# One transformer block on one core: joint first pieces, narrow constants, matmuls on zeros, new engine orders

**Profiler page.** The page is one execution under the profiler, slowest core; times in us unless marked ns, Lnnn a source line. Parts: engine busy times, 40 slices in busy tenths (PEclk is TensorE's granted clock), DMA queues, the critical chain, the costliest instruction groups (busy, mean ns, idle before and its releaser), DMA issues.

```text
span 253.8 us, 5248 instructions
## 1 busy us (share of the span) xinstructions
PE 243.0 (96%) x2040; PEld 219.0 (86%) x2040; DVE 163.8 (65%) x385; ACT 148.1 (58%) x296; POOL 85.7 (34%) x92
## 2 busy tenths in 40 slices
...
GB/s 230 391 305 174 262 94 61 66 88 123 3 3 0 11 119 41 85 203 7 167 39 3 4 0 0 4 0 82 86 0 13 155 165 0 0 3 0 0 45 41
DMA packets 13208, 19.50 MB, mean 77 GB/s; under 512 B 1136, under 2 KB 8448, under 8 KB 13184
## 3 DMA queue, kind: packets, MB, share of 16 engines
...
...
## 4 chain that ended last, share of the span: by engine, by line
PE 87%; DMA 3%; DVE 3%; SPq 2%; POOL 2%; ACT 1%; issue 1%; POOLq 0%; DVEq 0%; ACTq 0%
PE psum L353 84%; DMA raw<-w 3%; POOL w1l L695 2%; ACT w1h L607 1%; PE psum L392 1%; SPq L306 1%; PE psum L440 1%; PE psum L418 1%; PE psum L414 1%; PE psum L458 1%; DVE nk L764 0%; DVE w1l L872 0%; DVE x2t_l L833 0%; POOL rstd L666 0%; ACT ps L588 0%
## 5 line engine op out<-in xcount | busy, mean ns | idle before, releaser
L617 ACT ACTIVATE hid_h<-psum,keep_sb 128x512 fp32r<-128x512 f32 (+1 forms) x80 | 48.5, 606 | 64.2 <-PE psum L353 59.2
L877 DVE TENSOR_TENSOR hid_l<-hid,hid_h 128x512 fp32r<-128x512 f32 (+1 forms) x80 | 50.0, 637 | 51.1 <-ACT hid L618 50.9
L353 PE MATMUL psum<-w2h,hid_h 128*128 128x256 f32 x256 | 73.3, 286 | 0.0
L353 PE MATMUL psum<-w2h,hid_l 128*128 128x256 f32 x256 | 72.4, 283 | 0.0
L353 PE MATMUL psum<-w2l,hid_h 128*128 128x256 f32 x256 | 72.4, 283 | 0.0
L353 PE MATMUL psum<-x2t_h,w1h 128*128 128x512 f32 (+1 forms) x160 | 57.3, 358 | 1.2 <-DVE x2t_l L833 1.2
L353 PE MATMUL psum<-x2t_l,w1h 128*128 128x512 f32 (+1 forms) x160 | 56.0, 350 | 0.0
L353 PE MATMUL psum<-x2t_h,w1l 128*128 128x512 f32 (+1 forms) x160 | 55.5, 347 | 0.0
L353 PEld LDWEIGHTS psum<-w2h,hid_h 128*128 128x128 f32 x256 | 48.9, 191 | 2.4
L353 PEld LDWEIGHTS psum<-w2l,hid_h 128*128 128x128 f32 x256 | 48.9, 191 | 1.7
L353 PEld LDWEIGHTS psum<-w2h,hid_l 128*128 128x128 f32 x256 | 48.9, 191 | 0.0
...
## 6 DMA issues: line engine op xcount, KB each, us to landing
raw<-w SPq DMA_DIRECT2D x48, 256.0 KB, 2.9
xt<-x_t SPq DMA_DIRECT2D x8, 384.0 KB, 5.2
out<-acc SPq DMA_DIRECT2D x8, 128.0 KB, 2.1
wtok_sb<-wtok_t SPq DMA_DIRECT2D x2, 384.0 KB, 4.2
...
keep_sb<-keep SPq DMA_DIRECT2D x1, 490.5 KB, 6.2
acc<-setup SPq DMA_DIRECT2D x1, 416.0 KB, 6.2
hid<-setup SPq DMA_DIRECT2D x1, 128.0 KB, 6.1
```

The lines of the kernel that those rows point to most:

```text
L353: return pe.matmul(o, a, b, start=first, stop=last, skip_group_check=not group)
L617: act.activation(hid_h[:, fc, 0:width], ps, ACT.Relu, bias=b1)
L877: dve.tensor_tensor(hid_l[:, fc, 0:width], hid[:, k % HR, 0:width], hid_h[:, fc, 0:width].bitcast(F32), ALU.subtract).then_inc(hidl_ready, 1)
```

**Timings so far.**

| what | value |
|---|---|
| median of three runs | 255.79 us (255.38 to 256.07) |
| the profiled execution's own time | 255.61 us |
| its span | 253.8 us |
| busy in the span: PE, VectorE, ScalarE, GpSimd | 243.0, 163.8, 148.1, 85.7 us |
| busy from 40 to 50 us: PE, VectorE, ScalarE | 8.82, 9.51, 8.12 us |
| token tile, load of one group | 384.0 KB |
| half of the patch weights | 384.0 KB |
| constants: `keep`, `setup` without the bias, bias, `value` | 490.5, 416.0, 128.0, 17.0 KB |
| one piece of expert weights | 256.0 KB |
| granted TensorE clock, every slice | 0.9 of full speed or more |

**Computes.**

```python
out = jnp.einsum('bnf,of->bno', p, W) + b + pos_emb          # f = 768, o = 256
# attention, per head of 16 columns; rms_norm with weights of length 16
q_c_norm = _rms_norm((xh @ W_DQ.T) @ W_UQ.T, q_norm_w)
q = concatenate([q_c_norm, q_c_norm @ W_QR.T])
kv = (xh @ W_DKV.T) @ W_UKV.T;  k_c, v_c = kv[..., :16], kv[..., 16:]
k = concatenate([_rms_norm(k_c, k_norm_w), xh @ W_KR.T])
out = (softmax(q @ k.T * scale + causal) @ v_c) @ W_O.T
# feed-forward, four experts, 256 -> 1024 -> 256
h = relu(einsum('bsd,edf->bsef', x, W1) + b1);  y = einsum('bsef,efd->bsed', h, W2) + b2
# each token adds up to four experts' y, weighted by u / i from a sigmoid gate
h = patches;  h = h + attn(layernorm(h));  h = h + ffn(layernorm(h))
```

**Patch.**

- The tokens of group 0 and the patch weights come as three joint pieces of 256 KB, each with two of the six chunks of both; `patch.0.c` waits only for its own piece. Tokens of group 4 are later loaded into the same tile.
- The constants are no longer sent repeated for every head: four of them are widened by one ScalarE copy (`wide`), the others are read broadcast. `keep` becomes 629 columns, of which the first 341 (170.5 KB) come early and 288 (144.0 KB) after the third token tile. Position rows and the bias come as one load of 256 KB; `setup` is gone.
- TensorE runs eight matmuls on zeros before its list.
- The order of the loads and the lists of all engines are new.

```diff
+WARM = 8
 SP_ORDER = """
-x.1-3 w.0-5 x.4 w.6-7 x.5 w.8 x.6 w.9 x.7 w.10-11 b2 w.12-47
+w.0-3 x.4 w.4-5 x.5 w.6-7 x.6 w.8-10 x.7 w.11 b2 w.12-47
 PE_ORDER = """
-patch.0.0-5 setup patch.1.0-1 setupv patch.1.2-5 hnt.0 patch.2.0-1 proj.0 patch.2.2 hnt.1 patch.2.3-4 proj.1
-patch.2.5 patch.3.0 keys.0 patch.3.1-5 scores.0 patch.4.0 keys.1 patch.4.1-5 probs.0 patch.5.0 hnt.2 patch.5.1-3
+patch.0.0-5 setup patch.1.0-1 setupv patch.1.2-5 hnt.0 patch.2.0-2 proj.0 patch.2.3-5 patch.3.0 hnt.1 patch.3.1-3
+proj.1 patch.3.4 keys.0 hnt.2 patch.3.5 patch.4.0-5 scores.0 keys.1 patch.5.0-4 scores.1 hnt.3 probs.0 patch.5.5
...
 ACT_ORDER = """
-hi.0.0-2 hnt.0 squares.0 hnt.1 root.0 squares.1 hi.0.3 hi.1.0 root.1 queries.0 values.1 hi.1.1-2 exp.0 queries.1
+hi.0.0-1 hnt.0 hi.0.2-3 squares.0 values.0 hnt.1 root.0 hi.1.0-2 squares.1 values.1 root.1 queries.0 hnt.2 hi.1.3
...
 DVE_ORDER = """
-position resid.0 stats.0 norm.0 setupv setupw resid.1 stats.1 norm.1 values.0 sums.0 normqk.0 values.1 sums.1
+position resid.0 stats.0 setupv norm.0 setupw resid.1 stats.1 values.0 norm.1 sums.0 resid.2 stats.2 normqk.0
...
 POOL_ORDER = """
-power.0 lo.0.0-2 power.1 values.0 lo.0.3 lo.1.0-1 power.2 lo.1.2 power.3-4 lo.1.3 power2.0-1 values.2-3 lo.3.0-3
+power.0 lo.0.0-1 power.1 lo.0.2-3 power.2 lo.1.0-3 power.3 lo.2.0-1 power.4 lo.2.2-3 lo.3.0 power2.0 power.5
...
+PIECES = KF // 2
+PIECE_W = 2 * P + 2 * D
-for _n, _w in (("pos", 256), ("wq", 256), ("wu", 256), ("b1", 32), ("bu", 1), ("ident", 128),
-               ("block", HC), ("par", 2), ("quad", 4), ("causal", T), ("eps", 1), ("power", 1), ("thresh", E), ("share", E * E)):
+for _n, _w in (("wdq", HD), ("wdkv", 2 * HD), ("wkr", HD), ("wuq", HD), ("wuk", 2 * HD), ("wqr", HD), ("wq", HD), ("wk", HD),
+               ("ident", 128), ("block", HC), ("par", 2), ("quad", 4), ("causal", T), ("eps", 1), ("power", 1),
+               ("bu", 1), ("thresh", E), ("share", E * E), ("wu", 256), ("b1", 32)):
...
+        def patches_t(g, c):
+            return head_sb[:, c // 2, (c % 2) * P:(c % 2 + 1) * P] if g % XR == 0 else xt[:, g % XR - 1, c, :]
+        def patch_weights(c):
+            return head_sb[:, c // 2, 2 * P + (c % 2) * D:2 * P + (c % 2 + 1) * D]
...
-            load_x(0)
-            sp.dma_start(wtok_sb[:, 0:KF // 2, :], wtok[:, 0:KF // 2, :]).then_inc(ld_wtok[0], 16)
-            sp.dma_start(wtok_sb[:, KF // 2:, :], wtok[:, KF // 2:, :]).then_inc(ld_wtok[1], 16)
-            sp.dma_start(keep_sb[:, :], keep).then_inc(ld_keep, 16)
-            sp.dma_start(setup_columns(*SETUP["bias"]), setup[:, slice(*SETUP["bias"])]).then_inc(ld_bias, 16)
-            sp.dma_start(value_columns(0, VALUE_W), value).then_inc(ld_setup, 16)
-            sp.dma_start(setup_columns(0, SETUP["bias"][0]), setup[:, 0:SETUP["bias"][0]]).then_inc(ld_setup, 16)
+            for i in range(PIECES):
+                sp.dma_start(head_sb[:, i, :], head[i]).then_inc(ld_piece[i], 16)
+            late = KEEP["wu"][0]
+            sp.dma_start(keep_sb[:, 0:late], keep[:, 0:late]).then_inc(ld_keep, 16)
+            sp.dma_start(value_columns(0, VALUE_W), value).then_inc(ld_value, 16)
+            sp.dma_start(first_columns(0, 2 * D), first).then_inc(ld_first, 16)
+            load_x(1)
+            load_x(2)
+            sp.dma_start(keep_sb[:, late:], keep[:, late:]).then_inc(ld_late, 16)
+            load_x(3)
...
             def setup_products():
-                pe.wait_ge(ld_keep, 16)
-                pe.wait_ge(ld_setup, 32)
+                pe.wait_ge(wide_ready, 1)
+                pe.wait_ge(ld_value, 16)
...
             def patch(g, c):
+                if g == 0 and c % 2 == 0:
+                    pe.wait_ge(ld_piece[c // 2], 16)
...
-                r = mm(patch_bank(g)[:, 0:D], xt[:, g % XR, c, :], wtok_sb[:, c, :], c == 0, c == KF - 1)
+                r = mm(patch_bank(g)[:, 0:D], patches_t(g, c), patch_weights(c), c == 0, c == KF - 1)
...
+            pe.wait_ge(scratch_ready, 1)
+            for _ in range(WARM):
+                mm(bank[1][:, 0:P], vt[:, 0, 0, :], vt[:, 0, 1, :], True, True)
...
             act.wait_ge(ld_keep, 16)
+            act.activation(hid[:, 2, :].rearrange("p (n h d) -> p n h d", n=4, h=HC),
+                           keep_sb[:, 0:4 * HD].rearrange("p (n d) -> p n d", n=4).unsqueeze(2).to_broadcast([P, 4, HC, HD]),
+                           ACT.Copy).then_inc(wide_ready, 1)
...
             def setup_position():
-                dve.wait_ge(ld_keep, 16)
-                dve.wait_ge(ld_bias, 16)
-                link(dve.tensor_tensor(kp("pos"), kp("pos"), st("bias"), ALU.add))
+                dve.wait_ge(ld_first, 16)
+                link(dve.tensor_tensor(pos[:, :], first_columns(0, D), first_columns(D, 2 * D), ALU.add))
...
+            dve.memset(vt[:, 0, :, :], 0.0).then_inc(scratch_ready, 1)
```

More of the change, by code:

```diff
@@ L53 @@
 SP_ORDER = """
-x.1-3 w.0-5 x.4 w.6-7 x.5 w.8 x.6 w.9 x.7 w.10-11 b2 w.12-47
+w.0-3 x.4 w.4-5 x.5 w.6-7 x.6 w.8-10 x.7 w.11 b2 w.12-47
 """
 PE_ORDER = """
-patch.0.0-5 setup patch.1.0-1 setupv patch.1.2-5 hnt.0 patch.2.0-1 proj.0 patch.2.2 hnt.1 patch.2.3-4 proj.1
-patch.2.5 patch.3.0 keys.0 patch.3.1-5 scores.0 patch.4.0 keys.1 patch.4.1-5 probs.0 patch.5.0 hnt.2 patch.5.1-3
-hnt.3 scores.1 context.0 patch.5.4-5 probs.1 patch.6.0-3 context.1 x2t.0 patch.6.4-5 patch.7.0-4 proj.2 x2t.1
-patch.7.5 up.0.0 proj.3 up.0.1-2 keys.2 up.0.3-4 hnt.4 scores.2 up.0.5-6 keys.3 up.0.7 down.0.0 up.1.0 down.0.1
@@ L61 @@
[L61 to L70, removed]
@@ L71 @@
-up.8.0 down.7.1 up.8.1 down.7.2 up.8.2 down.7.3 up.8.3 down.7.4 up.8.4 down.7.5 up.8.5 down.7.6 up.8.6 down.7.7
-up.8.7 down.8.0 up.9.0 down.8.1 up.9.1 down.8.2 up.9.2 down.8.3 up.9.3 down.8.4 up.9.4 down.8.5 up.9.5 down.8.6
-up.9.6 down.8.7 up.9.7 down.9.0-7
+patch.0.0-5 setup patch.1.0-1 setupv patch.1.2-5 hnt.0 patch.2.0-2 proj.0 patch.2.3-5 patch.3.0 hnt.1 patch.3.1-3
+proj.1 patch.3.4 keys.0 hnt.2 patch.3.5 patch.4.0-5 scores.0 keys.1 patch.5.0-4 scores.1 hnt.3 probs.0 patch.5.5
+patch.6.0-1 context.0 probs.1 patch.6.2-5 context.1 patch.7.0 proj.2 x2t.0 patch.7.1-5 x2t.1 proj.3 up.0.0-1 keys.2
@@ new lines @@
+up.0.2-3 scores.2 up.0.4 keys.3 up.0.5-6 scores.3 up.0.7 down.0.0 up.1.0 probs.2 down.0.1 up.1.1 down.0.2 probs.3
+up.1.2 down.0.3 context.2 hnt.4 up.1.3 hnt.5 down.0.4 context.3 up.1.4 down.0.5 up.1.5 down.0.6 x2t.2 up.1.6 x2t.3
+down.0.7 proj.4 up.1.7 down.1.0 up.2.0 down.1.1 up.2.1 down.1.2 up.2.2 proj.5 keys.4 down.1.3 up.2.3 down.1.4 up.2.4
+down.1.5 up.2.5 down.1.6 up.2.6 down.1.7 up.2.7 hnt.6 down.2.0 up.3.0 down.2.1 keys.5 up.3.1 down.2.2 up.3.2 hnt.7
+scores.4-5 down.2.3 up.3.3 down.2.4 up.3.4 down.2.5 probs.4-5 up.3.5 down.2.6 up.3.6 context.4-5 down.2.7 up.3.7
@@ new lines @@
+down.3.0 up.4.0 down.3.1 up.4.1 down.3.2 x2t.4 up.4.2 down.3.3 x2t.5 up.4.3 down.3.4 proj.6 up.4.4 proj.7 down.3.5
+up.4.5 down.3.6 up.4.6 down.3.7 keys.6 up.4.7 keys.7 scores.6 down.4.0 up.5.0 down.4.1 up.5.1 probs.6 scores.7
+down.4.2 context.6 probs.7 up.5.2 context.7 down.4.3 up.5.3 down.4.4 x2t.6-7 up.5.4 down.4.5 up.5.5 down.4.6 up.5.6
+down.4.7 up.5.7 down.5.0 up.6.0 down.5.1 up.6.1 down.5.2 up.6.2 down.5.3 up.6.3 down.5.4 up.6.4 down.5.5 up.6.5
+down.5.6 up.6.6 down.5.7 up.6.7 down.6.0 up.7.0 down.6.1 up.7.1 down.6.2 up.7.2 down.6.3 up.7.3 down.6.4 up.7.4
@@ L74 @@
+down.6.5 up.7.5 down.6.6 up.7.6 down.6.7 up.7.7 down.7.0 up.8.0 down.7.1 up.8.1 down.7.2 up.8.2 down.7.3 up.8.3
+down.7.4 up.8.4 down.7.5 up.8.5 down.7.6 up.8.6 down.7.7 up.8.7 down.8.0 up.9.0 down.8.1 up.9.1 down.8.2 up.9.2
+down.8.3 up.9.3 down.8.4 up.9.4 down.8.5 up.9.5 down.8.6 up.9.6 down.8.7 up.9.7 down.9.0-7
 """
 ACT_ORDER = """
-hi.0.0-2 hnt.0 squares.0 hnt.1 root.0 squares.1 hi.0.3 hi.1.0 root.1 queries.0 values.1 hi.1.1-2 exp.0 queries.1
-keys.1 hnt.2 probs.0 hi.1.3 hi.2.0 exp.1 hi.2.1-2 probs.1 hi.2.3 hi.3.0 hnt.3 hi.3.1 x2t.0 hi.3.2 sigmoid.0
@@ L78 @@
[L78 to L82, removed]
@@ L83 @@
-hidden.4.3-4 root.7 hidden.4.5 queries.6 keys.6 hidden.4.6-7 exp.6 hidden.5.0 queries.7 probs.6 keys.7 hidden.5.1-2
-exp.7 probs.7 hidden.5.3-4 x2t.6 sigmoid.2 hidden.5.5 x2t.7 hidden.5.6-7 hidden.6.0-7 hidden.7.0-6 hi.9.0-2
-hidden.7.7 hi.9.3 hidden.8.0-6 hi.11.0-2 hidden.8.7 hi.11.3 hidden.9.0-7
+hi.0.0-1 hnt.0 hi.0.2-3 squares.0 values.0 hnt.1 root.0 hi.1.0-2 squares.1 values.1 root.1 queries.0 hnt.2 hi.1.3
+hi.2.0-2 queries.1 exp.0 hi.2.3 probs.0 exp.1 hnt.3 hi.3.0-1 probs.1 hi.3.2-3 squares.2 x2t.0 root.2 x2t.1 squares.3
@@ new lines @@
+hidden.0.0-1 root.3 queries.2 hidden.0.2-4 queries.3 hidden.0.5-6 exp.2 hidden.0.7 sigmoid.0 hidden.1.0 exp.3
+hidden.1.1 probs.2 hidden.1.2 probs.3 hnt.4 hidden.1.3 hnt.5 hidden.1.4-5 x2t.2 hidden.1.6 x2t.3 squares.4
+hidden.1.7 root.4 hidden.2.0-2 sigmoid.1 queries.4 squares.5 hidden.2.3-5 root.5 hidden.2.6-7 hnt.6 hi.4.0
+hidden.3.0 hi.4.1-2 hidden.3.1 queries.5 hidden.3.2 hnt.7 hi.4.3 exp.4 hidden.3.3 exp.5 hidden.3.4 probs.4
```

(94 more changed lines are left out.)

21 lines of the change are left out of this document (10 added, 11 removed).

**After the run.** Change in run time: -0.61%.

The changed kernel takes 254.29 us (median of four, 253.89 to 254.6) against 255.92 us of the kernel before (median of four): 1.63 us less, a ratio of 0.9939 with a 95% interval of 0.9923 to 0.9955. The forecast was 251.9 us, with 249.8 to 254.3 as its range: the direction is right, the time lies at the slow end of the range, and the gain is 1.6 instead of 3.9 us.

The account below looks back on a forecast made before the run. TensorE was taken to bound the kernel, busy 243.0 of 253.8 us. The terms 3.1 - 0.5 + 1.3 gave about 3.9 us won: 251.9 us, from 249.8 to 254.3, faster with chance 0.85.

Parts of the forecast that it names:

- 2.6 from the start: TensorE's start: first patch group done about 3.1 us earlier, less 0.5 us lost before or in the setup products.
- of the later waits the new orders should remove half: TensorE's later waits, 2.6 us together: the new orders of loads and engine lists should save 1.3 us.
- the way to a bad end: Between 40 and 60 us: remade orders make TensorE wait longer than the start wins, about 257.0 us; slower 0.08.
- The first piece is 256 KB, the third lands near 5.0: Joint loads at the start: first piece moved at 2.7 us, landing near 3.6; third landing near 5.0 us.
- the forecast 6.1 us: End of TensorE's first patch group, with matmuls on zeros before it: near 6.1 instead of 9.28 us.
- 0.3 to 0.8 us lost before the setup products: Second token tile queues behind all pieces and constants, landing near 7.8 us; costs 0.3 to 0.8 us of the win.
- That the zeros matter: Start of TensorE: twelve slow first patch matmuls, 4.27 us, would take about 3.1 at the later pace; 1.2 us slowness.
- not near 13: First projections near 13 us instead of 15.96, as ScalarE copies transposed tokens after two weight pieces instead of three.
- The tail: End of the kernel: TensorE busy almost without a gap, then the last store; forecast to stay unchanged.

**Why the prediction was wrong.**

The direction was right: the kernel became 1.6 us faster. The gain was forecast as 3.9 us, 2.6 from the start and 1.3 from waits that the new lists would take away.

The main cause of the missing gain is GpSimd's subtractions for the low parts of the expert weights. The new lists give GpSimd 16 of them between 12 and 50 us instead of 8, and beside one VectorE's operations from SBUF to SBUF took up to 1.2 us instead of 0.4 there, and 1.54 us at 98.8 us; the ones with an input in PSUM kept their 0.42 us. VectorE ran without gaps at those places, so TensorE waited for it: at 21, 22, 41 and 104 us, 1.8 us in all. With these subtractions cut to 8 of 512 columns and no list altered, all four waits disappeared and the kernel took 251.16 us, 3.1 us less. The same cut in the kernel before gave only 1.05 us, there by way of GpSimd's own list, where a step that VectorE needs stood 1.3 us behind three subtractions. So without the subtractions the change is worth 3.7 us, nearly the forecast; with them, 1.6. That the subtractions cost this is shown; how much of the 3.1 us comes from slowed VectorE operations and how much from GpSimd's list being shorter was not measured apart. The Trainium skill, page "SBUF — State Buffer", section "Who interferes with whom", says that a VectorE operation with two SBUF inputs contends with a GpSimd instruction that reads SBUF, that a `tensor_scalar` in a two-port form contends too, and that whichever issues first holds the shared ports while the other is blocked. The trace agrees: 1.19 us against 0.41 for the product of two SBUF tiles, 0.99 against 0.41 for the scale and shift, nothing for the operations with one input in PSUM, and the long operations ended 0.14 to 0.28 us after the subtraction beside them. Which form the scale and shift ran in no run here shows.

The step that failed most was "of the later waits the new orders should remove half", which was to give 1.3 us and gave nothing. Both old waits are gone, 2.6 us (keys at 19.4 us, split tokens at 44 us), but 1.8 us of new ones and some longer busy time of TensorE came in their place: from the setup products on the kernel gained nothing further. Nor are both due to the new lists: with the lists of before and the rest of the change it took 254.39 us, the same, and there the keys' wait was already down to 0.3 us. The prediction had named VectorE, 95% busy between 40 and 60 us, as the way to a bad end, but had looked only at how much it has to do, not at how long its operations take beside another engine.

The other failed step was the start, 1.9 us instead of 2.6. "The first piece is 256 KB, the third lands near 5.0" was a mistake in size: the pieces are of 384.0 KB, as many bytes together as the tokens of group 0 and the patch weights were before, and the third one is usable at 6.8 us. By the forecast's own rates three pieces of the right size would have moved at 5.4 us and landed near 6.2 (an estimate); the other 0.6 us are mostly a longer time from the bytes to their use. The first group ended at 7.9 instead of the forecast 6.1 us. Of the "0.3 to 0.8 us lost before the setup products" nothing was seen between the matmuls: they followed at 7.91 us, since the narrower constants had been widened by then, against 9.85 us before. The error in size cost little: with only two pieces ahead, 768 KB, the setup products started 0.76 us earlier, and the kernel took 254.52 us, no less than with three.

That the zeros matter was right, but not by themselves: zeros added to the kernel before gave 256.2 us, nothing, as the setup constants still came at 10 us; half of those executions also had a lower granted clock for a while, but the other half won nothing either. Without zeros the changed kernel took 255.4 us. So of the measured 1.6 us about 1.1 need the zeros and the loads together, and in the medians the lists add nothing.

The first projections came at 14.48 us, not near 13. The tail, the last store behind the last matmul, stayed as it was.
